# Feature attention of layer 2: how the spread queries are placed in SBUF

## The chip, the cores and the metric

The kernel runs on one core of a Trainium2 chip. Its time is the device time of one execution in microseconds; lower is better. The engines are TensorE (PE, its weight loads PEld), VectorE (DVE), ScalarE (ACT), GpSimd (POOL) and SyncE (SP), which here only issues DMA transfers.

## The reference

A model of four layers works on 16 sequences of 128 tokens with 128 features. The change is in the first half of layer 2, an attention over features: for each sequence `b` and token `t` there is a 128x128 matrix of scores between features.

```python
x = _layernorm(h)
Q_f, K_f, V_f = lin(x, W_qf, b_qf), lin(x, W_kf, b_kf), lin(x, W_vf, b_vf)
ctx_f = softmax(Q_f * K_f, axis=-1) * V_f
Q_t, K_t, V_t = lin(x, W_qt, b_qt), lin(x, W_kt, b_kt), lin(x, W_vt, b_vt)
scores_t = einsum('bti,btj->btij', Q_t, K_t)
ctx_t = einsum('btij,btj->bti', softmax(scores_t, axis=-1), V_t)
h = h + ctx_f + ctx_t
```

## The kernel before

`l2_attention` goes through 16 batches (one sequence each, `b`). A batch has 8 steps (`STEPS_B`), a step 16 tokens, and two rounds of 4 steps (`ROUNDS` = 2, index `k`). The outer product of a token's query and key is made on TensorE with the tokens on the partitions: for 32 partitions (16 tokens, each twice, once for positive and once for negative queries) the weights are the keys and the moving operand is a *spread* query, a matrix that for each of its 16 token slots (`GRP`) holds the 128 queries of that token on that token's partitions and zero elsewhere. Two partitions per token let the kernel subtract the key's maximum or minimum, whichever bounds the score.

The engines work as a pipeline, coupled by semaphores:

- GpSimd copies the tokens twice side by side (`double`, L2667), then makes the spread queries: two products (L2680, one for each round, 128x2048) of the query, repeated over the 16 slots, with a mask `hot` that is 1 or -1 on a partition's own slot and 0 elsewhere. The buffers `spread` are double by batch. On its queue, `double(b + 1)` stands before the products of batch `b`.
- TensorE projects queries and keys (`rounds`, L2575, once a batch) and the features' part (`freqs`, L2581); `args` (L2595) makes the scores of a step into two pairs of PSUM banks, `totals` (L2609) sums the exponentials into the one bank `pn`. The order is written out: `args(step + 1)`, then `totals(step)`; `rounds(b + 1)` after step 0 and `freqs(b + 1)` after step 2 of a batch. `totals` waits for `taken`, the copy of the step before out of `pn`. The scores of the next batch's first step stand ahead of the sums of step 7.
- ScalarE takes exponentials of 128x1024 (L2658), two a step.
- VectorE copies `pn` to `sums` each step (L2740). After the copy of step 1 it does `rounds(b + 1)`, which ends with `keys` (L2701) and `query` (L2703, 128x256); after step 2 `freq_out(b)` (L2718 to L2723); after step 3 `freq_low(b + 1)` (L2709 to L2713); after step 6 `finish(b - 1)`.
- SyncE loads the constants, then for each batch stores the sums of each round in four transfers (L2555) when `taken` allows, waits until they have landed, and fetches numerators and masses back in four transfers (L2563, L2565), which `finish` uses one batch later.

Of the kernel before, what the change touches and what calls it, by code (L numbers as in the profile page):

```python
# [2499 lines left out]
def l2_attention(nc, core, d):  # L2500
    W6 = 6 * D
    STEPS = B * STEPS_B
    with ExitStack() as st:
# [6 lines left out]
        with Stage(nc, "l2a") as s:  # L2510
            w, bias, bias_v = s.sb("w", [P, W6]), s.sb("bias", [P, W6]), s.sb("bias_v", [P, 1])
            hot, half = s.sb("hot", [P, GRP]), s.sb("half", [P, 3])
            columns = s.sb("columns", [P, N // QUAD * (QUAD + 1) + 32])

            def two(n, shape):
# [4 lines left out]
            query, twice = two("query", [P, ROUNDS, D]), two("twice", [P, ROUNDS, D])  # L2520
            spread = [[s.sb(f"spread{p}{r}", [P, GRP, D]) for r in range(ROUNDS)] for p in range(2)]
            linf, f, fsum, fmax = two("linf", [P, 3 * D]), two("f", [P, D]), two("fsum", [P, 1]), two("fmax", [P, 1])
# [7 lines left out]
            twice_ready = s.sem("twice_ready")  # L2530
            lin_made, lin_taken, keys_ready, query_ready, spread_ready = (s.sem(n) for n in (
                "lin_made", "lin_taken", "keys_ready", "query_ready", "spread_ready"))
            linf_made, linf_taken, f_low, f_exp = (s.sem(n) for n in ("linf_made", "linf_taken", "f_low", "f_exp"))
# [8 lines left out]
            with nc.Block() as block:  # L2542
                @block.sync
                def _(sp):
                    sp.dma_start(w[:], d["L2a_w"]).then_inc(loaded, 16)
                    sp.dma_start(bias[:], d["L2a_b"].partition_broadcast(P)).then_inc(loaded, 16)
                    sp.dma_start(bias_v[:], d["L2a_bv"]).then_inc(loaded, 16)
                    sp.dma_start(hot[:], d["L2a_hot"]).then_inc(loaded, 16)
                    sp.dma_start(half[:], d["L2a_half"]).then_inc(loaded, 16)
                    for b in range(B):  # L2550
                        p, turn = b % 2, b // 2
                        for k in range(ROUNDS):
                            sp.wait_ge(taken, STEPS_B * b + 4 * k + 4)
                            for r in range(4):
                                sp.dma_start(core.sums_scratch[b, k, r].rearrange("g a n -> a g n"),  # L2555
                                             sums[p][32 * r:32 * r + QUAD + 1, 4 * k:4 * k + 4, :]).then_inc(stored[p], 16)
                        sp.wait_ge(stored[p], 128 * (turn + 1))
                        if b >= 2:
                            sp.wait_ge(finished, b - 1)
                        for k in range(ROUNDS):  # L2560
                            part = slice(64 * k, 64 * k + 64)
                            here = core.sums_scratch[b, k]
                            sp.dma_start(num[p][part, :], bass.AP(here.tensor, here.offset, [  # L2563
                                [(QUAD + 1) * BANK, 16], [BANK + D, QUAD], [1, D]])).then_inc(fetched[p], 16)
                            sp.dma_start(mass[p][part, :], here[:, :, QUAD, :].rearrange("r g n -> (r g) n"))\  # L2565
                                .then_inc(fetched[p], 16)

                @block.tensor
                def _(pe):
# [14 lines left out]
                    def args(step):  # L2584
                        b, k, g = step // STEPS_B, step % STEPS_B // 4, step % 4
                        p = b % 2
                        if g == 0:
                            pe.wait_ge(keys_ready, b + 1)
                            pe.wait_ge(spread_ready, 2 * b + k + 1)
                        for r in range(4):  # L2590
                            pair = 2 * step + r // 2
                            if r % 2 == 0 and pair >= 3:
                                pe.wait_ge(exp_ready, pair - 2)
                            rows = slice(32 * r, 32 * r + 32)
                            mm = pe.matmul(pa[pair % 3][:, r % 2 * BANK:(r % 2 + 1) * BANK], keys[p][rows, k, :],  # L2595
                                           spread[p][k][rows, QUAD * g:QUAD * (g + 1), :].rearrange("p a i -> p (a i)"),
                                           start=True, stop=True)
# [14 lines left out]

                    pe.wait_ge(loaded, 80)
                    rounds(0)
# [18 lines left out]
                def _(act):  # L2633
                    act.wait_ge(blank, 1)
                    act.wait_ge(loaded, 80)
                    for g in range(4):
# [24 lines left out]
                def _(pool):  # L2661
# [8 lines left out]
                    double(0)  # L2670
                    pool.wait_ge(loaded, 80)
                    for b in range(B):
                        p = b % 2
                        if b + 1 < B:
                            double(b + 1)
                        pool.wait_ge(query_ready, b + 1)
                        for k in range(ROUNDS):
                            if b >= 2:
                                pool.wait_ge(args_made, 2 * (STEPS_B * (b - 2) + 4 * k + 4))
                            pool.tensor_tensor(spread[p][k][:], over_mid(query[p][:, k, :], GRP), over_last(hot[:], D),  # L2680
                                               ALU.mult).then_inc(spread_ready, 1)

                @block.vector
                def _(dve):
                    link = Link(dve, dve_step)
                    dve.memset(columns[:], 1.0).then_inc(blank, 1)
                    dve.wait_ge(loaded, 80)

                    def rounds(b):
# [12 lines left out]
                            .then_inc(keys_ready, 1)  # L2702
                        dve.tensor_scalar(query[p][:], lin[p][:, :, 0, :], half[:, 0:1], 0.0, ALU.mult, ALU.max)\  # L2703
                            .then_inc(query_ready, 1)
# [850 lines left out]
```

## Time and profile before

| | |
|---|---|
| median of 3 runs | 4259.9 us (4253.88 to 4261.9) |
| the profiled execution's own time | 4244.89 us |
| its span | 4243.1 us |
| mean granted TensorE clock over the span | 0.798 |
| TensorE busy | 2675.7 us (63%) |
| VectorE busy | 2362.1 us (56%) |
| ScalarE busy | 1302.1 us (31%) |
| GpSimd busy | 1071.3 us (25%) |
| GpSimd in L2680 | 115.5 us, 32 instructions |

The profile is that of one execution. Its span is what the instructions cover; its own time is 1.8 us longer, and lies below the three timed runs. The shares of busy time are averages over many stages that have different limits; the stage of the change runs from about 2519 us to 2985 us of the span.

### The profile page before, as it was taken

The page shows a single profiled execution, that of the slowest core. Times are in us where ns is not written, and L with a number is a line of the kernel's source. Part 1 is how long each engine was busy: PE and PEld are TensorE (multiplying, and loading weights), DVE is VectorE, ACT ScalarE, POOL GpSimd, SP SyncE. Part 2 cuts the span into 40 slices and gives each one's busy share as a digit, 9 for nine tenths or more (in the row PEclk, how much of TensorE's full clock was granted, in tenths as well). Part 3 has the DMA queues.
Part 4 walks back from the last instruction along what each step waited for, and adds up shares of the span by engine and source line. Part 5 has one row for each costly group of instructions (what it writes and reads, how often), then busy time and mean ns, then how long its engine had stood idle before and what let it go on. Part 6 is the DMA issues. An engine that isn't in the chain of part 4 may idle for free. (4 is left out here: it accounts for less than half of the span.)

```text
span 4243.1 us, 92272 instructions
## 1 busy us (share of the span) xinstructions
PE 2675.7 (63%) x36266; PEld 1909.2 (45%) x36266; DVE 2362.1 (56%) x4353; ACT 1302.1 (31%) x2944; POOL 1071.3 (25%) x1934
## 2 busy tenths in 40 slices
PE   1374738898664999994189257778263155528785
PEld 1164426666432888883088132222251022217674
DVE  2444667787454555555422236665325899955553
ACT  2232313444341222221044135556123011114342
POOL 4020202222100444441222302222120265500310
PEclk9676769999887999997599678888586577757777
DMA  1240254554002000000098000001140122101100
GB/s 33 45 123 2 90 154 123 121 139 113 23 15 77 0 0 0 0 0 3 25 303 288 27 14 16 18 17 19 66 157 6 61 93 85 79 9 38 42 4 17
DMA packets 272049, 259.28 MB, mean 61 GB/s; under 512 B 127726, under 2 KB 231094, under 8 KB 267430
## 3 DMA queue, kind: packets, MB, share of 16 engines
q1 hardware_dynamic: 263398, 238.84, 19.4%
q0 software_dynamic: 8416, 17.25, 1.2%
q8 instruction: 153, 2.51, 0.2%
q14 instruction: 82, 0.67, 0.1%
HBM read 198.34 MB, written 57.68 MB: 60 GB/s over the span
## 5 line engine op out<-in xcount | busy, mean ns | idle before, releaser
L3248 PE MATMUL p_ms_py<-s_ms_state,ident_sb 128*128 128x512 f32 x256 | 186.5, 896 | 269.7 <-DVE s_ms_state L3229 269.7
L1939 PE MATMUL p_ls_pz<-s_ls_parts,s_ls_U 128*128 128x48 bf16 x7680 | 295.9, 184 | 3.6 <-DVE s_ls_parts L2090 3.6
L3185 POOL TENSOR_TENSOR s_ms_fed<-l3a_dtu,s_ms_bn 128x2048 f32<-128x2048 f32 x32 | 206.6, 6459 | 309.2 <-DMA s_ms_cn<-bc_scratch 177.8
L3226 DVE TENSOR_TENSOR_SCAN s_ms_state<-s_ms_decay,s_ms_fed 128x2048 f32<-128x2048 f32 x32 | 270.3, 8447 | 8.5 <-POOL s_ms_fed L3185 7.4
L2658 ACT ACTIVATE s_l2a_e<-p_l2a_pa 128x1024 f32<-128x1024 f32 x256 | 247.8, 1020 | 80.2 <-PE p_l2a_pa L2595 76.0
L1939 PEld LDWEIGHTS p_ls_pz<-s_ls_parts,s_ls_U 128*128 128x128 bf16 x7680 | 246.0, 96 | 10.2 <-DVE s_ls_parts L2090 4.4
L3248 PEld LDWEIGHTS p_ms_py<-s_ms_state,ident_sb 128*128 128x128 f32 x256 | 71.9, 295 | 385.0 <-DVE s_ms_state L3229 297.8
L2609 PE MATMUL p_l2a_pn<-s_l2a_e,s_l2a_columns 128*32 128x512 f32 x1024 | 159.3, 699 | 81.6 <-DVE s_l2a_sums L2740 80.3
L2062 DVE TENSOR_REDUCE s_ls_sums<-p_ls_pz 128x128 f32<-128x384 f32 (+1 forms) x256 | 116.8, 456 | 136.7 <-PE p_ls_pz L1939 136.3
L2680 POOL TENSOR_TENSOR s_l2a_spread<-s_l2a_query,s_l2a_hot 128x2048 f32<-128x2048 f32 x32 | 115.5, 3630 | 298.2 <-DVE s_l2a_query L2703 298.2
L2595 PE MATMUL p_l2a_pa<-s_l2a_spread,s_l2a_keys 32*128 32x512 f32 x1024 | 183.9, 715 | 3.9 <-ACT s_l2a_e L2658 2.9
L2740 DVE COPY s_l2a_sums<-p_l2a_pn 128x512 f32<-128x512 f32 x128 | 88.4, 691 | 162.6 <-PE p_l2a_pn L2609 161.6
L1980 PE MATMUL p_ls_idle_bank<-s_ls_U 128*128 128x48 bf16 x5952 | 168.5, 183 | 0.0
L1939 PE MATMUL p_ls_pz<-s_ls_parts,s_ls_W 128*128 128x48 bf16 x3072 | 127.9, 184 | 59.5 <-POOL s_ls_parts L2038 59.5
L1980 PEld LDWEIGHTS p_ls_idle_bank<-s_ls_U 128*128 128x128 bf16 x5952 | 157.7, 96 | 0.0
L2002 ACT ACTIVATE s_ls_gates<-s_ls_sums 128x96 f32<-128x96 f32 (+1 forms) x256 | 67.3, 263 | 289.2 <-DVE s_ls_sums L2062 289.2
L1939 PEld LDWEIGHTS p_ls_pz<-s_ls_parts,s_ls_W 128*128 128x128 bf16 x3072 | 115.7, 96 | 73.2 <-issue 73.2
L1955 PE MATMUL p_ls_pz<-l1a_z,ident_sb 128*128 (+2 forms) x512 | 115.6, 308 | 51.3 <-DVE s_ls_U L2056 50.7
L3201 ACT ACTIVATE s_ms_decay<-l3a_dt,s_ms_a_here 128x2048 f32<-128x2048 f32 x32 | 64.0, 2001 | 273.0 <-DVE s_ms_state L3226 273.0
L2413 ACT ACTIVATE s_e_mid<-p_e_up,s_e_weights 128x128 f32<-128x128 f32 x384 | 104.7, 384 | 112.4 <-PE p_e_up L2386 112.4
L1576 DVE TENSOR_TENSOR s_dm_part<-s_dm_blocks,s_dm_Zb 128x31 f32<-128x31 f32 (+15 forms) x248 | 110.9, 447 | 44.0 <-DMA s_dm_blocks<-block_scratch 37.1
L1579 DVE TENSOR_TENSOR s_dm_Zb<-s_dm_Zb,s_dm_part 128x135 f32<-128x135 f32 (+7 forms) x240 | 124.4, 518 | 8.2
(816 smaller groups left out, 6694.5 us busy)
## 6 DMA issues: line engine op xcount, KB each, us to landing
s_e_weights<-L1f_experts SPq DMA_DIRECT2D x96, 514.0 KB, 5.1
s_e_weights<-L2f_experts SPq DMA_DIRECT2D x23, 768.0 KB, 4.4
s_ms_bn<-bc_scratch SPq DMA_DIRECT2D x16, 1024.0 KB, 4.4
s_ms_cn<-bc_scratch SPq DMA_DIRECT2D x16, 1024.0 KB, 6.5
rel_scratch<-s_pos_padded SPq DMA_DIRECT2D x16, 516.0 KB, 4.9
s_l0a_pos<-rel_scratch SPq DMA_DIRECT2D x16, 512.0 KB, 5.0
qk_scratch<-s_dp_qk SPq DMA_DIRECT2D x16, 512.0 KB, 2.9
s_dm_near<-qk_scratch SPq DMA_DIRECT2D x16, 512.0 KB, 4.7
```

The costliest lines, as they stand in the source:

```text
L1579: link(dve.tensor_tensor(Zg[:, 0:t, t:], Zg[:, 0:t, t:], here, ALU.subtract))
L1939: mm = pe.matmul(pz[l][q][:, c * 3 * B:(c + 1) * 3 * B], w(c), x, start=False, stop=(i == len(terms) - 1), skip_group_check=True)
L1955: pe.matmul(pz[l][q][:, 0:chunks[l] * 3 * B].rearrange("p (c s b) -> p s c b", s=3, b=B)[:, 0], core.ident[:], z[l][:, bass.ds(t * 4 * n[l ...
L1980: pe.matmul(idle_bank[:, 0:3 * B], U1[:, 0, 0:P], U1[:, 0, 0:3 * B], start=True, stop=True)
L2062: dve.tensor_reduce(sums[l][:].rearrange("p (c b) -> p c b", b=B), pz[l][q][:, 0:chunks[l] * 3 * B].rearrange("p (c s b) -> p c b s", s=3, ...
L2595: mm = pe.matmul(pa[pair % 3][:, r % 2 * BANK:(r % 2 + 1) * BANK], keys[p][rows, k, :], spread[p][k][rows, QUAD * g:QUAD * (g + 1), :].rea ...
L2609: mm = pe.matmul(pn[32 * r:32 * r + 32, :], columns[:, at:at + 32], e[pair % 4][:, r % 2 * BANK:(r % 2 + 1) * BANK], start=True, stop=True)
L2658: act.activation(e[pair % 4][:], pa[pair % 3][:], ACT.Exp).then_inc(exp_ready, 1)
L2680: pool.tensor_tensor(spread[p][k][:], over_mid(query[p][:, k, :], GRP), over_last(hot[:], D), ALU.mult).then_inc(spread_ready, 1)
L3185: pool.tensor_tensor(fed[c][:], dtu[:, c, :], bn[p][:], ALU.mult).then_inc(fed_ready[c], 1)
L3226: dve.tensor_tensor_scan(state[c][:], decay[c][:], fed[c][:], 0.0, ALU.mult, ALU.add)\
L3248: mm = pe.matmul(py[c][:, part], core.ident[:], state[c][:, part], start=first, stop=True, skip_group_check=True)
```

## The change

The spread queries are no longer computed. GpSimd clears both `spread` buffers once at the start, and for each batch SyncE copies the queries into their slots with 16 transfers within SBUF, one for each slot `n`: from the 8 partitions `n`, `n + 16`, ... of `query` to the slot `n` of the same partitions in `spread`, both rounds at once, 2 x 512 bytes a partition, 8 KB a transfer. The zeros around them stay from the clearing. Since the sign that the mask carried is gone with it, VectorE multiplies the query once more by the sign (a second instruction, linked to the first), and waits before it until the transfers from the same buffer two batches ago have landed. `place(b + 1)` stands on SyncE's queue ahead of the stores of batch `b`. TensorE waits for all 16 transfers before the first scores of a round; before, it waited for the product of its own round. The load of `hot` goes. GpSimd keeps only the clearing and the doubled copies.

```diff
-            spread = [[s.sb(f"spread{p}{r}", [P, GRP, D]) for r in range(ROUNDS)] for p in range(2)]
+            spread = two("spread", [P, ROUNDS, GRP, D])
...
-                    sp.dma_start(hot[:], d["L2a_hot"]).then_inc(loaded, 16)
                     sp.dma_start(half[:], d["L2a_half"]).then_inc(loaded, 16)
+                    def place(b):
+                        sp.wait_ge(query_ready, b + 1)
+                        if b >= 2:
+                            sp.wait_ge(args_made, 2 * STEPS_B * (b - 1))
+                        else:
+                            sp.wait_ge(spread_clear, 2)
+                        for n in range(GRP):
+                            sp.dma_start(spread[b % 2][n:P:GRP, :, n, :], query[b % 2][n:P:GRP, :, :])\
+                                .then_inc(spread_in[b % 2], 16)
+
+                    place(0)
                     for b in range(B):
                         p, turn = b % 2, b // 2
+                        if b + 1 < B:
+                            place(b + 1)
...
-                            pe.wait_ge(spread_ready, 2 * b + k + 1)
+                            pe.wait_ge(spread_in[p], 16 * GRP * (b // 2 + 1))
...
                     double(0)
-                    pool.wait_ge(loaded, 80)
-                    for b in range(B):
-                        p = b % 2
-                        if b + 1 < B:
-                            double(b + 1)
-                        pool.wait_ge(query_ready, b + 1)
-                        for k in range(ROUNDS):
-                            if b >= 2:
-                                pool.wait_ge(args_made, 2 * (STEPS_B * (b - 2) + 4 * k + 4))
-                            pool.tensor_tensor(spread[p][k][:], over_mid(query[p][:, k, :], GRP), over_last(hot[:], D),
-                                               ALU.mult).then_inc(spread_ready, 1)
+                    for p in range(2):
+                        pool.memset(spread[p][:], 0.0).then_inc(spread_clear, 1)
+                    for b in range(1, B):
+                        double(b)
...
-                        dve.tensor_scalar(query[p][:], lin[p][:, :, 0, :], half[:, 0:1], 0.0, ALU.mult, ALU.max)\
+                        if b >= 2:
+                            dve.wait_ge(spread_in[p], 16 * GRP * (b // 2))
+                        link(dve.tensor_scalar(query[p][:], lin[p][:, :, 0, :], half[:, 0:1], 0.0, ALU.mult, ALU.max))
+                        dve.tensor_scalar(query[p][:], query[p][:], half[:, 0:1], None, ALU.mult)\
                             .then_inc(query_ready, 1)
```

## Rows read from the trace of the kernel before

**Rows 1.** One line, L2723: ns least/median/most, first and last start.

```profile
L2723 DVE TENSOR_TENSOR resid<-resid,s_l2a_f x16: 292/3579/3580, 2551.4 to 2964.7; 128x128 f32<-128x128 f32 x16
```

**Rows 2.** Waits, 2500 to 3020 us: who waited for whom, total, times, longest.

```profile
PE p_l2a_pn L2609 <- DVE s_l2a_sums L2740: 80.3, 15, 5.4
```

**Rows 3.** Instructions in order of time, one batch: start us, duration us.

```profile
2657.89 0.35 DVE L2703 TENSOR_SCALAR s_l2a_query<-s_l2a_lin,s_l2a_half 128x256 f32<-128x256 f32 x1
2658.16 0.69 DVE L2740 COPY s_l2a_sums<-p_l2a_pn 128x512 f32<-128x512 f32 x1
2658.32 7.22 POOL L2680 TENSOR_TENSOR s_l2a_spread<-s_l2a_query,s_l2a_hot 128x2048 f32<-128x2048 f32 x2 [19.92 <-DVE s_l2a_query L2703]
...
2659.27 2.81 DVE L2720 SCALAR_TENSOR_TENSOR s_l2a_f<-s_l2a_f,s_l2a_fsum,s_l2a_linf 128x128 f32<-128x128 f32 x1
...
2662.11 3.58 DVE L2723 TENSOR_TENSOR resid<-resid,s_l2a_f 128x128 f32<-128x128 f32 x1
...
2665.73 0.69 DVE L2740 COPY s_l2a_sums<-p_l2a_pn 128x512 f32<-128x512 f32 x1
...
2666.47 1.93 PE L2609 MATMUL p_l2a_pn<-s_l2a_e,s_l2a_columns 128*32 128x512 f32 x8 [5.35 <-DVE s_l2a_sums L2740]
...
2667.57 0.29 DVE L2713 TENSOR_SCALAR s_l2a_f<-s_l2a_f,s_l2a_fmax 128x128 f32<-128x128 f32 x1
...
2668.34 2.90 PE L2595 MATMUL p_l2a_pa<-s_l2a_spread,s_l2a_keys 32*128 32x512 f32 x8
...
2673.72 1.06 PE L2609 MATMUL p_l2a_pn<-s_l2a_e,s_l2a_columns 128*32 128x512 f32 x8
...
2674.72 1.31 PE L2595 MATMUL p_l2a_pa<-s_l2a_spread,s_l2a_keys 32*128 32x512 f32 x8
...
2677.09 0.69 DVE L2740 COPY s_l2a_sums<-p_l2a_pn 128x512 f32<-128x512 f32 x1
...
2685.38 0.35 DVE L2703 TENSOR_SCALAR s_l2a_query<-s_l2a_lin,s_l2a_half 128x256 f32<-128x256 f32 x1
```

**Rows 4.** Instructions in order of time, VectorE in the last batch.

```profile
2964.28 0.35 DVE L2720 SCALAR_TENSOR_TENSOR s_l2a_f<-s_l2a_f,s_l2a_fsum,s_l2a_linf 128x128 f32<-128x128 f32 x1
...
2967.47 0.69 DVE L2740 COPY s_l2a_sums<-p_l2a_pn 128x512 f32<-128x512 f32 x1 [1.31 <-PE p_l2a_pn L2609]
...
2973.95 0.69 DVE L2740 COPY s_l2a_sums<-p_l2a_pn 128x512 f32<-128x512 f32 x1
```

**Rows 5.** Stretches: us, busy PE, PEld, DVE, ACT, POOL, PEclk, DMA share, GB/s.

```profile
2666.00:2671.00 5.00, 4.53 (x16) 1.20 (x16) 2.44 (x6) 2.67 (x4) 0.07 (x1) 0.50 0.19 32
2673.00:2685.00 12.00, 12.00 (x86) 3.35 (x78) 6.58 (x13) 9.43 (x10) 0.00 (x0) 1.00 0.10 18
```

**Rows 6.** One tile, the query, made in L2703.

```profile
L2703 DVE TENSOR_SCALAR s_l2a_query<-s_l2a_lin,s_l2a_half x16: 346/348/349, 2528.1 to 2937.4; 128x256 f32<-128x256 f32 x16
```

**Rows 7.** One line, the stores of the sums: ns of issue least/median/most.

```profile
L2555 SPq DMA_DIRECT2D sums_scratch<-s_l2a_sums x128: 250/458/1247, 2555.7 to 2976.0; - x128
```

**Rows 8.** One line, the fetches of the masses L2565: issue to landing.

```profile
DMA to landing us min/median/max: 2.0/2.1/3.0
```

**Rows 9.** SyncE's queue in order of time, two batches: start us, duration us.

```profile
2677.81 2.55 SPq L2555 DMA_DIRECT2D sums_scratch<-s_l2a_sums  x4
2683.41 0.45 SPq L2563 DMA_DIRECT2D s_l2a_num<-sums_scratch  x1
...
2685.19 0.59 SPq L2565 DMA_DIRECT2D s_l2a_mass<-sums_scratch  x1
...
2694.57 1.92 SPq L2555 DMA_DIRECT2D sums_scratch<-s_l2a_sums  x2
```

**Rows 10.** One line, a memset of GpSimd in another stage: ns least/median/most.

```profile
L1533 POOL MEMSET s_dm_raw<- x2: 947/950/952, 544.9 to 545.8; 128x1024 f32 x2
```

**Rows 11.** ScalarE in order of time, the stage's first exponentials of scores.

```profile
2536.08 2.83 ACT L2658 ACTIVATE s_l2a_e<-p_l2a_pa 128x1024 f32<-128x1024 f32 x3
```

**Rows 12.** GpSimd in order of time, the stage's first instructions.

```profile
2518.93 0.52 POOL L2667 COPY s_l2a_twice<-l2a_uT 128x128 f32<-128x128 f32 x2 [125.71 <-POOLq L59]
```

More of the change, by code:

```diff
@@ L2511, in l2_attention @@
             w, bias, bias_v = s.sb("w", [P, W6]), s.sb("bias", [P, W6]), s.sb("bias_v", [P, 1])
-            hot, half = s.sb("hot", [P, GRP]), s.sb("half", [P, 3])
+            half = s.sb("half", [P, 3])
             columns = s.sb("columns", [P, N // QUAD * (QUAD + 1) + 32])
@@ L2530, in l2_attention @@
             twice_ready = s.sem("twice_ready")
-            lin_made, lin_taken, keys_ready, query_ready, spread_ready = (s.sem(n) for n in (
-                "lin_made", "lin_taken", "keys_ready", "query_ready", "spread_ready"))
+            lin_made, lin_taken, keys_ready, query_ready = (s.sem(n) for n in (
+                "lin_made", "lin_taken", "keys_ready", "query_ready"))
+            spread_clear, spread_in = s.sem("spread_clear"), s.pair("spread_in")
             linf_made, linf_taken, f_low, f_exp = (s.sem(n) for n in ("linf_made", "linf_taken", "f_low", "f_exp"))
@@ L2595, in args @@
                             mm = pe.matmul(pa[pair % 3][:, r % 2 * BANK:(r % 2 + 1) * BANK], keys[p][rows, k, :],
-                                           spread[p][k][rows, QUAD * g:QUAD * (g + 1), :].rearrange("p a i -> p (a i)"),
+                                           spread[p][rows, k, QUAD * g:QUAD * (g + 1), :].rearrange("p a i -> p (a i)"),
                                            start=True, stop=True)
@@ L2611, in totals @@
                         mm.then_inc(sums_made, 1)
-                    pe.wait_ge(loaded, 80)
+                    pe.wait_ge(loaded, 64)
                     rounds(0)
@@ L2634, in _ @@
                     act.wait_ge(blank, 1)
-                    act.wait_ge(loaded, 80)
+                    act.wait_ge(loaded, 64)
                     for g in range(4):
@@ L2686, in _ @@
                     dve.memset(columns[:], 1.0).then_inc(blank, 1)
-                    dve.wait_ge(loaded, 80)
+                    dve.wait_ge(loaded, 64)
                     def rounds(b):
```

## The prediction

> **What bounds the kernel now.** One core runs a long chain of stages and the change touches one of them, so I read that stage alone: the lines that are long for their size, the waits there, one batch in order of time, the last batch, then SyncE's own queue. L2723 adds a 128x128 tile and takes 3579 ns in the median, 292 at the least, with the last batch's start the last of its 16 [rows 1]. The waits show what such instructions cost: TensorE sat idle before L2609 for 80.3 us in 15 pieces, ended by VectorE's copy L2740 [rows 2]. One batch shows why [rows 3]. The two GpSimd products L2680 run from 2658.32 for 7.22 us. L2720 starts inside the first and ends with it (2662.08); L2723 starts next and ends (2665.69) where the second ends, at 2665.54, within the looseness of GpSimd's records. Only then does the copy of step 3 run (2665.73), 7.57 us after that of step 2 (2658.16), and TensorE, which may not refill the bank before it, restarts at 2666.47. In the last batch GpSimd multiplies nothing, and L2720 takes 0.35 us, L2723 its 0.29 [rows 1, 4]. So the products, hidden as work, hold VectorE, and VectorE holds the path in 15 of 16 batches.
>
> The stall has a second price. Behind it the granted clock is 0.50 (the 1.2 GHz level) in 2666 to 2671 us, against 1.00 (2.4 GHz) in 2673 to 2685 [rows 5], and a group of matmuls of L2609 lasts 1.93 us instead of 1.06, one of L2595 2.90 instead of 1.31 [rows 3]. Away from the stall TensorE bounds the stage: it is busy 12.00 of 12.00 us in 2673 to 2685 [rows 5].
>
> **Removed: the 32 products.** Queries are made (L2703) at 2657.9 and, ten batches on, at 2937.4 [rows 3, 6]: 27.9 us a batch. The batch of rows 3 has 2685.38 - 2657.89 = 27.5 us. I rebuild it without the hold. From the copy of step 2 to that of step 7 it takes 2677.09 - 2658.16 = 18.93 us. New: step 2 to 3 is what VectorE does there, 2659.27 - 2658.16 = 1.11 us up to L2720, then 0.35 + 0.29 and gaps [rows 1, 3, 4], 1.9 us; step 3 to 4 likewise, 2667.57 + 0.29 - 2665.73 = 2.13 us and the next gap, 2.3 us; the other three steps go at TensorE's pace in the last batch, (2973.95 - 2967.47) / 3 = 2.16 us each, 6.5 us [rows 4]. Sum 10.7 us. The rest of the batch, 8.6 us, stays: period 19.3 us, 8.6 less than the mean of 27.9. About 5.7 of this (2.81 + 3.58 - 0.35 - 0.29) is the hold, the rest the clock.
>
> **Added on VectorE: a second product of the queries.** It has the form of L2703, 348 ns [rows 6], and sits before the copy of step 2, for which TensorE waits; with the link between the two I put 0.4 us on the path. Its wait is for transfers of two batches earlier, long landed. Period 19.7 us, saving 8.2 us in each of 15 batches, 123 us. Eight steps at 2.16 us and the projections (half a step's work each) leave TensorE hardly any idle time in 19.7 us, so no more is to be had.
>
> **Added on SyncE: sixteen transfers a batch.** They start when the query is ready (Q, 2658.24 in rows 3, then 0.4 later) and all must land before TensorE's first scores for the next batch, which are at 2674.72 in rows 3 and, rebuilt, 1.9 + 2.3 + 2 x 2.16 - 0.1 = 8.4 us after Q. Needed are 16 issues and the landing of the last, 2.1 us in the median of the fetches L2565 [rows 8]; I take 2.0, their least. No row has an issue of this shape (8 partitions, 16 runs of 512 B, 8 KB). The nearest is the store L2555 (5 partitions, 20 runs of 2 KB): least 250 ns, median 458, most 1247 [rows 7]. Four in a row take 2.55 us, of which the third and fourth 1.92 [rows 9], so the first two go at 0.32 us each. The bounds: 0.30 us from start to start below (the least, and a gap of 0.05), 0.64 for fetches above (0.59 and a gap), and 1.25 if the slowing of the fourth store carries over. I take 0.35, near the first two stores, since their count of runs is the nearest: 5.6 + 2.0 = 7.6 us against 8.4, hidden with 0.8 us to spare. At 0.48 they are 9.7 - 8.4 = 1.3 us late, at 0.64 they are 3.8.
>
> Does the slowing carry over? By bytes, 40 KB in 1.25 us is 0.25 us for 8 KB, below the issue itself; by transfers it is 1.25 each. Bytes are likelier, since a store and a new transfer differ in little else. The Trainium skill (SBUF — State Buffer, "Door 1: The DMA port swizzle") lets four neighbouring partitions share one port of 27.2 GB/s; by it an estimate for 32 KB of a store is 1.2 us, beside the row's 1.25, while the new transfers, spread over more ports, would need 0.1. Another page of the Trainium skill speaks against the change (DMA: Bandwidth & Descriptors, "Anatomy of one DMA"): a transfer pays about 2.0 us whatever its size. If sixteen paid it in turn, an estimate would be 32 us a batch and a kernel near 4500 us; the trace agrees on the 2.0, but not on the turn: four stores are issued in 2.55 us and the fetch that waits for all starts 3.05 us later [rows 9].
>
> Behind them on SyncE stand the stores of the batch: the first four lose nothing, since the last four wait for step 7 anyway. In rows 3 and 9 the scores are at 2674.72, these stores from 2677.81, landed by 2683.41, fetches issued by 2685.78: 11.1 us after the scores. The next query is ready 11.4 us after them (11.0, and 0.4). So SyncE is free 0.3 us before it is needed; lateness of up to 1 us more would eat the spare 0.8.
>
> **Moved at the start.** GpSimd clears 2 x 4096 columns. At 0.95 us for 1024 [rows 10] that is 7.6 us, from 2519.4, where the first doubled tile ends [rows 12], to 2527.0: before the first query, 2528.5 [rows 6] and 0.4. At the pace of the product (3.61 us for 2048 columns [rows 3]) it would end at 2533.9. The first scores then come at 2528.9 + 7.6 = 2536.5 and the first exponential about 1 us later, where it ran at 2536.08 [rows 11]: a loss of 1 us, 6 by the slow clearing. The later doubled tiles (L2667) are made earlier and nobody waits for them; one load of a constant goes.
>
> **Sum.** -123 + 1 = -122 us. The profiled execution took 4244.9 us (span 4243.1 and 1.8 around it) and would take 4123; it is 15 us below the median of the runs, 4259.9, from which I forecast 4138 us.
>
> **Rivals.**
> 1. The transfers are hidden: 4138. For it, the first two stores. Chance 0.60.
> 2. SyncE paces them at 0.48 to 0.64 us: 1.3 to 3.8 us late in 15 batches, 20 to 57 us given back, 4158 to 4195. At the upper end TensorE idles long enough that its clock may fall, 0.87 + 1.59 = 2.5 us a batch, 37 us more, 4232. For it, the store's median and the fetches; against it, those have more runs or more bytes. Chance 0.22.
> 3. Only the hold goes and the slow clock stays: the idle time of 80.3 less 6 and 1, 73 us, 4187. Against it, 1.00 wherever TensorE is not stalled [rows 5]. Chance 0.07.
> 4. Slower: each transfer to few partitions holds SyncE 1.25 us whatever its bytes. Then 20.0 + 2.0 = 22.0 us, 13.6 late, 5.4 a batch more than saved: 4342. It decides from (8.2 + 8.4 - 2.0) / 16 = 0.91 us each. Chance 0.08.
> 5. No change: L2720 and L2723 are long for another cause than L2680, and only 1 to 6 us come: 4261 to 4266. The last batch speaks against it. Chance 0.03.
>
> **Numbers.** 4138 us. Downwards the range takes in a batch 0.8 us better, 4126; upwards rival 3 and most of rival 2, 4210; the likeliest case alone has 4126 to 4150. A measurement of this kernel tells 0.2%, 8.5 us, from no change. Faster 0.60 + 0.22 + 0.07 = 0.89, within 0.2% 0.03, slower 0.08.
>
> **What the profile will show.** Right: the counterparts of L2720 and L2723 at 0.35 and 0.29 us in all 16 batches; no 5 us before the matmuls of L2609; a clock of 1.00 in steady batches; queries 19.7 us apart; sixteen issues within 5.6 us; scores that wait for no transfer. Wrong: scores that wait over 1 us a batch for the transfers, issues of 0.45 us and longer, or transfers that start late because SyncE is still fetching.

## The result and the profile after

The changed kernel took 4212.0 us (median of 4 runs, 4207.0 to 4220.0) against 4260.9 us before (4 runs, 4253.9 to 4264.3): ratio 0.989, interval 0.987 to 0.991. It is faster, by 49 us, where 122 were forecast; 4212 lies 2 us above the upper end of the range. The profiled execution took 4214.8 us (span 4213.0).

I read the stage alone. From SyncE's load of the stage's bias to the start of the last reciprocal of a mass it takes 464.8 us before (2519.3 to 2984.1) and 412.6 after (2523.6 to 2936.2): 52.2 less, beside 49 between the medians. The two profiled executions themselves differ by only 30 us (spans 4243.1 and 4213.0), since the parts outside the stage took 22 us longer after: 4.3 ahead of it, 17.8 behind it. No part of the change touches them; the part behind the stage takes 1259 us in the profile before, 1277 in the one after, and 1267 to 1272 in those of e1 to e7, e9 and e10.

One batch after, in order of time (start us, duration us), answering to [rows 3]; the last line is the next batch's query:

```profile
2654.69 0.35 DVE L2712 TENSOR_SCALAR s_l2a_query<-s_l2a_query,s_l2a_half 128x256 f32<-128x256 f32 x1
2654.96 0.68 DVE L2749 COPY s_l2a_sums<-p_l2a_pn 128x512 f32<-128x512 f32 x1
...
2656.07 0.35 DVE L2729 SCALAR_TENSOR_TENSOR s_l2a_f<-s_l2a_f,s_l2a_fsum,s_l2a_linf 128x128 f32<-128x128 f32 x1
2656.46 0.29 DVE L2732 TENSOR_TENSOR resid<-resid,s_l2a_f 128x128 f32<-128x128 f32 x1
...
2656.90 0.69 DVE L2749 COPY s_l2a_sums<-p_l2a_pn 128x512 f32<-128x512 f32 x1
...
2659.06 0.31 ACT L2659 ACTIVATE s_l2a_f<-s_l2a_f 128x128 f32<-128x128 f32 x1 [1.79 <-DVE s_l2a_f L2722]
...
2666.57 1.14 PE L2608 MATMUL p_l2a_pa<-s_l2a_spread,s_l2a_keys 32*128 32x512 f32 x8 [2.05 <-issue]
...
2677.61 0.35 DVE L2712 TENSOR_SCALAR s_l2a_query<-s_l2a_query,s_l2a_half 128x256 f32<-128x256 f32 x1
```

The hold is gone: L2729 takes 0.35 us where L2720 took 2.81, L2732 0.29 where L2723 took 3.58 [rows 3], and the copy of step 3 comes 1.94 us after that of step 2 instead of 7.57 (1.9 was forecast). But the first scores for the next batch (L2608) start 2666.57 - 2655.04 = 11.5 us after the query is ready, not 8.4, and TensorE sat idle for 2.05 us before them. The view puts such waits down to "issue", since it sees no releaser. SyncE's queue shows what they wait for:

```profile
2655.07 10.33 SPq L2557 DMA_DIRECT2D s_l2a_spread<-s_l2a_query  x16
2665.44 6.81 SPq L2568 DMA_DIRECT2D sums_scratch<-s_l2a_sums  x8
2674.79 0.52 SPq L2576 DMA_DIRECT2D s_l2a_num<-sums_scratch  x1
...
2676.61 0.60 SPq L2578 DMA_DIRECT2D s_l2a_mass<-sums_scratch  x1
2677.99 10.32 SPq L2557 DMA_DIRECT2D s_l2a_spread<-s_l2a_query  x16
```

Sixteen issues take 10.33 us, 0.645 each from start to start, and the last ends at 2665.40, 1.17 us before the scores. By line (ns least/median/most), and the clearing beside it:

```profile
L2557 SPq DMA_DIRECT2D s_l2a_spread<-s_l2a_query x256: 599/599/898, 2533.9 to 2903.3; - x128
...
L2685 POOL MEMSET s_l2a_spread<- x2: 3501/3502/3504, 2523.7 to 2527.1; 128x4096 f32 x2
```

In the waits of the stage (who waited for whom, total us, times, longest) the counterpart of the line of [rows 2] has shrunk from 80.3 to 6.0 us, and others have come up:

```profile
PE p_l2a_pa L2608 <- issue: 31.8, 15, 2.4
...
ACT s_l2a_f L2659 <- DVE s_l2a_f L2722: 27.1, 16, 1.8
...
PE p_l2a_pa L2608 <- DMA s_l2a_spread<-s_l2a_query: 9.7, 1, 9.7
...
PE p_l2a_pn L2622 <- DVE s_l2a_sums L2749: 6.0, 15, 0.4
```

Last, stretches around two such waits (columns as in [rows 5]). Behind the one at 2664.5 the clock stays at 1.00; behind the next, 23 us later, it falls to 0.58, with no more idle time in front of it than before. Of the 15 such waits (1.96 to 2.40 us) nine end in first scores that take 1.69 to 2.09 us instead of 1.14:

```profile
2667.00:2672.00 5.00, 5.00 (x40) 1.54 (x32) 1.38 (x2) 3.88 (x4) 0.00 (x0) 1.00 0.26 43
...
2686.00:2690.00 4.00, 1.96 (x19) 0.50 (x16) 2.27 (x5) 1.94 (x2) 0.00 (x0) 0.99 0.10 20
2690.00:2694.00 4.00, 4.00 (x24) 0.68 (x16) 0.69 (x1) 1.94 (x2) 0.00 (x0) 0.58 0.21 35
```

Batches follow each other at 23.8 us on average ((2893.16 - 2559.73) / 14 between the second query and the last), 27.9 before, 19.7 forecast. A batch in which the clock doesn't fall takes 22.92 us (2654.69 to 2677.61), one in which it does 24.33 (2677.61 to 2701.94). The ledger of the stage: 14 batches at 4.1 us saved, -57; from the stage's start to the second query 36.5 us instead of 28.2, +8.3; behind the last query 42.7 instead of 46.3, -3.6. Together -52.

### The profile page after: what moved, and what is told of

Read it like the earlier page. It is cut to its first block and busy times, and to the rows that moved or that the text cites. A ratio compares the mean times of both kernels' runs of the same rounds, so it can differ in the third digit from the quotient of the medians.

```text
span 4213.0 us, 92515 instructions
## 1 busy us (share of the span) xinstructions
PE 2672.8 (63%) x36266; PEld 1918.1 (46%) x36266; DVE 2277.3 (54%) x4369; ACT 1300.5 (31%) x2944; POOL 961.7 (23%) x1904
## 5 line engine op out<-in xcount | busy, mean ns | idle before, releaser
L2608 PE MATMUL p_l2a_pa<-s_l2a_spread,s_l2a_keys 32*128 32x512 f32 x1024 | 177.5, 678 | 48.2 <-issue 31.8
L2622 PE MATMUL p_l2a_pn<-s_l2a_e,s_l2a_columns 128*32 128x512 f32 x1024 | 143.8, 635 | 7.1 <-DVE s_l2a_sums L2749 6.0
L2608 PEld LDWEIGHTS p_l2a_pa<-s_l2a_spread,s_l2a_keys 32*128 32x128 f32 x1024 | 51.6, 193 | 163.5 <-issue 97.4
```

The lines of the kernel that those rows point to most:

```text
L2622: mm = pe.matmul(pn[32 * r:32 * r + 32, :], columns[:, at:at + 32], e[pair % 4][:, r % 2 * BANK:(r % 2 + 1) * BANK], start=True, stop=True)
```

## The experiments

The theory after the result (A): the hold is gone as forecast, and what is missing comes from the sixteen issues at 0.60 us instead of 0.30; SyncE's order and place in time are otherwise right. Its rivals: (B) the hold's removal was never worth 8.6 us a batch, and the rest is bound by something else; (C) the landing, not the issue, makes the scores late. Ratios are to the kernel before, in runs on the same chip.

**e1, no transfers from the third batch on.** `spread` keeps what the first two batches put there, so the scores of 14 batches use old queries; the waits of TensorE and VectorE for transfers ask for those first ones only.

```diff
 def place(b):
     sp.wait_ge(query_ready, b + 1)
+    if b >= 2:
+        return
```

> The changed kernel with the sixteen transfers of the first two batches only; later batches reuse those spread queries, so the attention of batches 2 to 15 is computed from stale queries. Theory A (SyncE's pace makes the scores late: 16 x 0.645 us and 1.2 us of landing put them 11.5 us after the query is ready, where the rebuilt batch wants them after 8.4, and the clock falls behind some of these waits): the wait of the scores goes, queries come 19.7 us apart instead of 23.8, 4.1 x 14 = 57 us less, about 4155 us. Theory B (the rebuilt batch of 19.7 us was wrong, TensorE and VectorE need more than 22): queries stay above 22 us apart and the time above 4185 us.

Measured: 4158.3 us, ratio 0.977 (0.975 to 0.979). The period is 20.8 us (the stores below, 2641.70 to 2662.50), the stage 369.1 us, the clock 1.00 throughout. SyncE's queue, then the wait that is left:

```profile
2641.70 12.39 SPq L2570 DMA_DIRECT2D sums_scratch<-s_l2a_sums  x8
...
2662.50 2.56 SPq L2570 DMA_DIRECT2D sums_scratch<-s_l2a_sums  x4
```

```profile
2663.89 0.31 ACT L2661 ACTIVATE s_l2a_f<-s_l2a_f 128x128 f32<-128x128 f32 x1 [1.79 <-DVE s_l2a_f L2724]
```

Of the 70 us between forecast and result (stage: 122 less 52) the transfers and their lateness carry 43.5 (412.6 - 369.1), as (A) has it. But 20.8 is not 19.7: 1.1 us a batch has another cause. ScalarE stands 1.79 us before the exponential of the frequencies, which VectorE's L2724 now releases later than ScalarE reaches it, and ScalarE's exponentials of scores are queued behind it. That is a small (B).

**e5, the same without that wait.** To e1 is added that ScalarE takes the frequencies' exponential four steps later, at step 1 of their own batch instead of step 5 of the one before.

```diff
-if step % STEPS_B == 5 and b + 1 < B:
-    freq(b + 1)
+if step % STEPS_B == 1 and b >= 1:
+    freq(b)
```

> The kernel without the transfers of batches 2 to 15 (their attention is computed from stale spread queries), and ScalarE's small exponential of the features' part taken from ahead of step 5 to step 1 of the next batch. With the transfers left out alone, queries came 20.8 us apart, not 19.7. Theory A (the 1.1 us are ScalarE's: its queue stops 1.8 us before step 5 until VectorE's L2722 is done, which the stall of the old kernel had covered): they now come 19.7 us apart and the time is 4158 - 15 = 4143 us. Rival (the second product of the queries costs more than 0.4 us, or VectorE is late in steps 2 to 4): 20.8 us and 4158 us stay.

Measured: 4149.4 us, 0.976 (0.974 to 0.977). Period 19.4 us, stage 352.3, 16.8 less than e1. The ratios of the two runs overlap, so it is the stage that shows the gain, not the whole time. The wait went from 27.0 us in 16 pieces to this:

```profile
ACT s_l2a_f L2661 <- DVE s_l2a_f L2724: 0.2, 1, 0.2
```

So without transfers and without this wait the batch takes 19.4 us beside the forecast 19.7: the rebuilt batch was right but for a queue of ScalarE that I had not followed.

**e6, the change itself with e5's move.** If the transfers end the wait, moving ScalarE's work can't help.

> The changed kernel, all transfers in place, with the same move of ScalarE's exponential. Theory A: the scores wait for the sixteenth transfer, 11.5 us after the query, whatever ScalarE does in between, so its 1.8 us are covered by that wait: 4212 us, within 4 us. Rival (the two delays add up): 4212 - 15 = 4197 us.

Measured: 4220.4 us, 0.992 (0.990 to 0.994); no gain, as expected. The loss was not expected: the stage takes 426.1 us, 13.5 more than after. The scores still start 11.5 us after the query (2658.74 to 2670.26). ScalarE's wait went from 27.1 us to 0.2, and the idle time before the scores grew by 21.0, from 31.8 us to this:

```profile
PE p_l2a_pa L2608 <- issue: 52.8, 15, 4.2
```

The transfers set the pace; ScalarE's 1.1 us are covered by them and cost nothing in the changed kernel. The idle pieces are longer (3.3 to 4.2 us), the first scores behind them are slow in 12 of 15 instead of 9, and the mean granted clock of the steady part (2600 to 2880 us) is 0.92 instead of 0.96. That this is the whole of the 13.5 us is argued only.

**e2, a semaphore for each group of four slots.** The scores of step `g` need only the four slots of that step; TensorE waits for these instead of for all sixteen.

```diff
-pe.wait_ge(spread_in[p], 16 * GRP * (b // 2 + 1))
+if k == 0:
+    pe.wait_ge(spread_in[g][p], 16 * QUAD * (b // 2 + 1))
```

> The changed kernel, with one pair of semaphores for every four slots, so that the scores of a step wait only for the four transfers that they read. Theory A: the first four have landed 4 x 0.645 + 1.2 = 3.8 us after the query, so no score waits for transfers, and the stage's start is about 7 us earlier. But SyncE's own loop then sets the pace: 10.3 (transfers) + 2.6 + 2.6 (stores) + 3.0 (landing) + 2.5 (fetches) = 21.0 us a batch, 23.8 before: 2.8 x 14 + 7 = 46 us less, about 4166 us. Theory B: the wait for the last transfer was not what held the scores; queries stay 23.8 us apart, and only the start gains, about 4205 us.

Measured: 4173.1 us, 0.981 (0.979 to 0.982), clock 1.00. The scores no longer wait for the last transfer. SyncE's rounds come 21.9 us apart from the second batch on, and its own work is the whole of that. The queries come 20.8 us apart for the next six batches, as in e1, until SyncE has fallen behind by what the separate waits allow; then they follow it (21.5 us on the mean of 14). One round of SyncE:

```profile
2656.98 10.32 SPq L2557 DMA_DIRECT2D s_l2a_spread<-s_l2a_query  x16
2667.34 5.86 SPq L2568 DMA_DIRECT2D sums_scratch<-s_l2a_sums  x8
2676.37 0.52 SPq L2576 DMA_DIRECT2D s_l2a_num<-sums_scratch  x1
...
2678.20 0.60 SPq L2578 DMA_DIRECT2D s_l2a_mass<-sums_scratch  x1
2678.89 10.32 SPq L2557 DMA_DIRECT2D s_l2a_spread<-s_l2a_query  x16
```

10.3 of issues, 5.9 of stores, 3.2 for the last of them to land, 2.4 of fetches: 21.8 us. In the changed kernel, too, SyncE was free only 0.3 us before the next query (2654.73 and 2655.04), and in the two batches after that 0.8 and 0.5.

**e7, two queues.** To e2 with e5's move: SyncE issues slots 0 to 7, GpSimd 8 to 15.

```diff
-for n in range(GRP):
+for n in range(GRP // 2):
     sp.dma_start(spread[b % 2][n:P:GRP, :, n, :], query[b % 2][n:P:GRP, :, :])
...
+for n in range(GRP // 2, GRP):
+    pool.dma_start(spread[b % 2][n:P:GRP, :, n, :], query[b % 2][n:P:GRP, :, :])
```

> Waits for four slots at a time, as in the run with step waits, ScalarE's exponential moved, and the last eight of the sixteen transfers issued by GpSimd, which is idle. Theory A (SyncE's serial issue was the bound with step waits, 21.9 us a batch): SyncE now needs 5.2 + 5.2 + 3.0 + 2.5 = 16 us a batch, and TensorE is the bound at 19.7 us: 4143 - 7 (an earlier start) = 4136 us. Rival (GpSimd's transfers are issued more slowly or land later than the steps want them, or share the engines' time with SyncE's): the third and fourth group of slots make steps 2 and 3 wait, 21 us a batch or more, 4160 us or above.

Measured: 4131.1 us, 0.971 (0.969 to 0.973), period 19.4, stage 337.0. The time is that of the forecast, 4138: the transfers do hide, once each queue carries eight. The run changes three things at once. By e1 and e5, 1.4 us of the period's fall from 21.9 to 19.4 are ScalarE's move (20.8 to 19.4), which shows only when SyncE is out of the way, and 1.1 the second queue; e2 with the move alone wasn't run. By line:

```profile
L2557 SPq DMA_DIRECT2D s_l2a_spread<-s_l2a_query x128: 599/600/758, 2541.1 to 2835.4; - x128
...
L2694 POOL DMA_DIRECT2D s_l2a_spread<-s_l2a_query x128: 549/593/654, 2541.7 to 2834.9; - x128
```

Two engines issue at 0.6 us each at the same time, so the price is the issuing engine's, not that of a resource they share.

**e3, one run of 1 KB instead of two of 512 B.** `spread` is laid out so that a slot's two rounds are neighbours. It asks whether the number of runs sets the issue, on which my 0.35 rested.

```diff
-spread = two("spread", [P, ROUNDS, GRP, D])
+spread = two("spread", [P, GRP, ROUNDS, D])
...
-sp.dma_start(spread[b % 2][n:P:GRP, :, n, :], query[b % 2][n:P:GRP, :, :])
+sp.dma_start(spread[b % 2][n:P:GRP, n, :, :], query[b % 2][n:P:GRP, :, :])
```

> The changed kernel with the two rounds of a slot side by side in spread, so that a transfer writes one run of 1 KB for each partition instead of two of 512 B, and is 8 runs instead of 16. If the 0.60 us of an issue comes from the number of runs or from the destination's extra dimension, it falls, to 0.33 us (what contiguous loads take) at best: scores 6.5 us after the query, no wait, 19.7 us a batch, about 4150 us. If it comes from both ends being in SBUF or from the partitions being 16 apart, it stays 0.60 us and the time stays at 4212 us.

Measured: 4182.2 us, 0.983 (0.981 to 0.985), between the two expectations. Half the runs, and the issue goes only from 599 to 557:

```profile
L2557 SPq DMA_DIRECT2D s_l2a_spread<-s_l2a_query x256: 557/557/714, 2527.8 to 2876.5; - x128
```

Sixteen now take 9.66 us, 0.67 less, and the time falls by 30 us (22.4 in the stage, 390.2). The period is 22.3 us in all batches but one. The clock of the steady part rises from 0.96 to 0.99: the waits are 1.3 to 1.8 us instead of 2.0 to 2.4, and none of the 15 ends in slow scores, where nine did. So the count of runs is not the price, and 0.67 us less lateness gave 1.5 us a batch, in part by the clock.

**e8, probes of the issue.** The change's kernel with a second pair of buffers, `dead`, that nobody reads: in place of the sixteen transfers stand sixteen of other shapes, so that scores see only the cleared buffer. It ran once.

```diff
+for n in (0, 1, 2):      # 8 partitions 16 apart, in SBUF -> the same, as in the change
+    sp.dma_start(to[n:P:GRP, :, n, :], of[n:P:GRP, :, :])
+for n in (3, 4, 5):      # 8 neighbouring partitions, SBUF -> SBUF
+    sp.dma_start(to[8 * n:8 * n + 8, :, n, :], of[8 * n:8 * n + 8, :, :])
+for n in (6, 7, 8):      # DRAM -> 8 neighbouring partitions
+    sp.dma_start(to[8 * n:8 * n + 8, :, n, :], rows[0:8, 0:2 * D])
+for n in (9, 10, 11):    # as the first, one run of 512 B
+for n in (12, 13):       # all 128 partitions, SBUF -> SBUF, 256 runs
+for n in (14, 15):       # DRAM -> 128 partitions
```

> One look at what an issue costs SyncE by its shape. The spread queries stay zero (the attention is left out in effect); the sixteen transfers of a batch go to spare buffers in six shapes. As in the change (8 partitions 16 apart, 2 runs each, SBUF to SBUF): 0.60 us. Theory P (the partitions' distance): 8 neighbouring partitions take 0.35 us, all else as before. Theory S (both ends in SBUF): 8 neighbouring partitions from DRAM take 0.35 us, from SBUF 0.60. Theory R (the runs): one run a partition takes 0.56 as measured with one run of 1 KB, and all 128 partitions with 256 runs take 1.0 us or more. Theory F (a fixed cost for any transfer that is not one block on both sides): 0.55 to 0.60 us for all of these, 128 partitions too.

Measured by line, in that order:

```profile
L2560 SPq DMA_DIRECT2D s_l2a_dead<-s_l2a_query x48: 599/655/764, 2530.8 to 2898.2; - x48
L2562 SPq DMA_DIRECT2D s_l2a_dead<-s_l2a_query x48: 685/719/767, 2532.9 to 2900.4; - x48
L2564 SPq DMA_DIRECT2D s_l2a_dead<-L2a_w x48: 278/299/804, 2535.2 to 2902.0; - x48
L2567 SPq DMA_DIRECT2D s_l2a_dead<-s_l2a_query x48: 557/597/635, 2536.4 to 2903.6; - x48
L2569 SPq DMA_DIRECT2D s_l2a_dead<-s_l2a_query x32: 635/654/690, 2538.3 to 2904.9; - x32
L2571 SPq DMA_DIRECT2D s_l2a_dead<-L2a_w x32: 437/528/617, 2539.7 to 2906.3; - x32
```

From DRAM to 8 partitions the transfer costs 0.30 us, to 128 of them 0.53; within SBUF it is 0.60 to 0.72, whatever the partitions, bytes and runs. The first shape is that of the change and has 0.655 in the median here against 0.599 there, so what stands around it on the queue moves an issue by some 0.06. From this I concluded that both ends in SBUF make the price. The next run took that at its word.

**e9, the query goes through DRAM.** One store of the query to DRAM, then sixteen transfers from there.

```diff
+sp.dma_start(core.query_scratch[b], query[b % 2][:]).then_inc(query_out, 16)
+sp.wait_ge(query_out, 16 * (b + 1))
 for n in range(GRP):
-    sp.dma_start(spread[b % 2][n:P:GRP, :, n, :], query[b % 2][n:P:GRP, :, :])
+    sp.dma_start(spread[b % 2][n:P:GRP, :, n, :], core.query_scratch[b, n:P:GRP])
```

> The changed kernel with the query first stored to a buffer in DRAM by one transfer, and the sixteen transfers reading from there. The probe gave 0.30 us an issue with a DRAM source against 0.60 to 0.72 with both ends in SBUF. Theory S (the issue is dear because both ends are in SBUF): 0.35 + 2.0 us for the way out, then 16 x 0.34 = 5.4 us, then 1.5 to 2.0 of landing: scores 9.3 to 9.8 us after the query instead of 11.5, where ScalarE's wait has them at 9.4 anyway. 2 us less a batch and a clock that falls less often: 2 x 14 to 3 x 14 us, 4170 to 4184 us. Rival (something else in the chain from query to scores holds, or the extra landing costs more than the issues save): 4212 us or above.

Measured: 4248.5 us, 0.999 (0.997 to 1.000), a miss of some 65 us; period 26.5, clock of the steady part 0.91. The issues did not get cheap:

```profile
L2559 SPq DMA_DIRECT2D s_l2a_spread<-query_scratch x256: 567/567/732, 2530.0 to 2936.1; - x128
```

16 of them take 9.79 us, and the detour puts 1.7 us in front: the scores start 12.9 us after the query (2661.96 to 2674.85), 1.4 later than in the change, and 12 of 15 first groups are slow. "Both ends in SBUF" fell as the only cause. The probe had changed two things at once: its DRAM transfer also went to neighbouring partitions.

**e11, the probe again, one thing at a time.** As e8, with these shapes:

```diff
+for n in (0, 1, 2):      # DRAM rows side by side -> partitions 16 apart
+for n in (3, 4, 5):      # DRAM rows 16 apart -> neighbouring partitions
+for n in (6, 7, 8):      # SBUF, 16 apart -> neighbouring
+for n in (9, 10, 11):    # SBUF, neighbouring -> 16 apart
+for n in (12, 13):       # control: DRAM side by side -> neighbouring
+for n in (14, 15):       # SBUF, 16 apart -> DRAM
```

> A second look at the cost of an issue, since sixteen transfers out of DRAM still took 0.57 us each. The spread queries stay zero (the attention is left out in effect); the transfers go to spare buffers, 8 KB each, two runs of 512 B for each of 8 partitions or rows. Theory D (a destination with partitions 16 apart costs 0.57 us whatever the source, neighbouring partitions from DRAM 0.30): rows side by side in DRAM to partitions 16 apart take 0.57, rows 16 apart in DRAM to neighbouring partitions 0.30, SBUF apart to SBUF neighbours 0.7, a store from partitions 16 apart to DRAM 0.57. Theory E (a distance on either side, or an SBUF source, costs): rows apart to neighbours 0.57 too. Control, rows side by side to neighbours: 0.30.

Measured by line, in that order:

```profile
L2561 SPq DMA_DIRECT2D s_l2a_dead<-L2a_w x48: 588/619/1102, 2525.0 to 2860.7; - x48
L2564 SPq DMA_DIRECT2D s_l2a_dead<-L2a_w x48: 283/300/473, 2527.1 to 2862.2; - x48
L2567 SPq DMA_DIRECT2D s_l2a_dead<-s_l2a_query x48: 616/660/692, 2528.3 to 2863.9; - x48
L2569 SPq DMA_DIRECT2D s_l2a_dead<-s_l2a_query x48: 597/622/642, 2530.4 to 2865.9; - x48
L2571 SPq DMA_DIRECT2D s_l2a_dead<-L2a_w x32: 293/380/473, 2532.3 to 2867.1; - x32
L2574 SPq DMA_DIRECT2D query_scratch<-s_l2a_query x32: 579/602/625, 2533.2 to 2868.1; - x32
```

Cheap (0.30 us; the control of the same kind has 0.29 at the least, 0.38 in the median) is, of these shapes, only a transfer between DRAM and neighbouring partitions; how far apart the rows in DRAM lie is nothing. Partitions 16 apart, at either end, cost about 0.6 even against DRAM, and so do both ends in SBUF, even with neighbouring partitions at both. The two don't add up. The store of [rows 7] writes from 5 neighbouring partitions to DRAM, and its least of 250 ns is of the cheap kind: it was the nearest row by count of partitions and of runs, and the wrong one by the ends. The probes show what a shape costs, not why.

**e4, the other way to lose the hold.** The kernel before, with GpSimd's products kept. VectorE's frequency work is moved to steps at which the products have ended, with the closing of the sums (`finish`) one step later and ScalarE's exponential moved as in e5; the lines below show VectorE's part.

```diff
-if g == 2:
+if g == 5:
     freq_out(b)
-if g == 3 and b + 1 < B:
+if g == 6 and b + 1 < B:
     freq_low(b + 1)
-if g == 6 and b >= 1:
+if g == 7 and b >= 1:
     finish(b - 1)
```

> The kernel before the change, GpSimd's products kept, with VectorE's small instructions moved out of their way: freq_out from after step 2 to after step 5, freq_low from after step 3 to after step 6, finish from after step 6 to after step 7, and ScalarE's exponential for them to step 1 of the next batch. Theory A (VectorE is stopped by the products only in instructions that read and write SBUF alone, and the copies out of PSUM run beside them): the products end 7.2 us after the query, the scores want them after 8.4, nothing waits, 19.3 us a batch instead of 27.9, 8.6 x 15 = 129 us less than the kernel before, about 4131 us. Rival (whatever VectorE does in those 7.2 us is held, or the products themselves become the bound): copies of the sums last several us or scores wait, and the time stays at 4212 or above.

Measured: 4128.9 us, 0.969 (0.966 to 0.971): 83 us faster than the change, with period 19.1, stage 333.9, clock 1.00 in 2600 to 2820 us. Beside it the 19.4 us of e5 and e7, which have the second product of the queries, put that product at 0.3 us (0.4 was forecast). One batch, in order of time:

```profile
2648.84 0.68 DVE L2740 COPY s_l2a_sums<-p_l2a_pn 128x512 f32<-128x512 f32 x1
2649.00 7.17 POOL L2680 TENSOR_TENSOR s_l2a_spread<-s_l2a_query,s_l2a_hot 128x2048 f32<-128x2048 f32 x2 [11.41 <-DVE s_l2a_query L2703]
...
2650.70 0.69 DVE L2740 COPY s_l2a_sums<-p_l2a_pn 128x512 f32<-128x512 f32 x1 [1.19 <-PE p_l2a_pn L2609]
...
2656.12 0.43 DVE L2720 SCALAR_TENSOR_TENSOR s_l2a_f<-s_l2a_f,s_l2a_fsum,s_l2a_linf 128x128 f32<-128x128 f32 x1
...
2656.59 0.29 DVE L2723 TENSOR_TENSOR resid<-resid,s_l2a_f 128x128 f32<-128x128 f32 x1
```

The products run as long as ever, and VectorE's copies out of PSUM run beside them at 0.69 us, unheld. What was held are two instructions that work on SBUF alone, and after the products they take 0.43 and 0.29.

**e10, half of e4.** In the kernel before, only the closing of the frequencies (L2720, L2723) is moved to step 5; the next batch's low part (L2711 to L2713) stays at step 3.

> The kernel before the change with freq_out alone moved to after step 5; freq_low stays after step 3, inside the stretch of GpSimd's products. Theory A (VectorE is held in every instruction that works on SBUF alone with two inputs or in a fast form, whichever function it is in): L2711 waits for the end of the first product and L2713 for that of the second, 7.2 us after the query; the copy of step 4 comes 3.2 us late, 22.5 to 24 us a batch: 4260 - 15 x (27.9 - 23.3) = 4191 us. Rival (only L2720 and L2723, with core.h or the shares among their operands, are held): L2711 and L2713 take 0.3 us and the time is that of the run with both functions moved, 4131 us.

Measured: 4232.7 us, 0.995 (0.993 to 0.997), period 26.7, between 25.4 and 27.1 from batch to batch. I had expected 4191 and a period of 22.5 to 24, with 4131 for the rival in which all of the hold goes. The hold moved to the instructions that now run beside the products:

```profile
2656.40 0.86 DVE L2711 TENSOR_TENSOR s_l2a_f<-s_l2a_linf 128x128 f32<-128x128 f32 x1
2657.29 0.28 DVE L2712 TENSOR_REDUCE s_l2a_fmax<-s_l2a_f 128x1 f32<-128x128 f32 x1
2657.61 3.19 DVE L2713 TENSOR_SCALAR s_l2a_f<-s_l2a_f,s_l2a_fmax 128x128 f32<-128x128 f32 x1
2660.73 0.68 DVE L2740 COPY s_l2a_sums<-p_l2a_pn 128x512 f32<-128x512 f32 x1
2660.84 0.31 ACT L2646 ACTIVATE s_l2a_f<-s_l2a_f 128x128 f32<-128x128 f32 x1 [4.80 <-DVE s_l2a_f L2713]
```

L2713 takes 3.19 us where it took 0.29 [rows 3]; the reduce between is not held. The mechanism is the expected one, the size is not: ScalarE, which runs in order, stands 4.8 us for L2713 (75.5 us in 16 pieces), its exponentials with it, TensorE waits for ScalarE 3.7 us a batch (59.3 in 16), and the clock of the steady part is 0.88. In the kernel before, where L2720 and L2723 hold up L2713 behind them, the same wait of ScalarE was longer still, 6.8 us (108.6 in 16). So half a reorder gives up 2 us of ScalarE's wait and keeps the rest; how the 7.6 us over e4's period divide between waits and clock was not measured.

## Why the prediction was wrong, step by step

- **The hold.** Right. 5.7 us of a batch were VectorE waiting out GpSimd's products; after the change the two instructions take 0.35 and 0.29 us, in e4 they do so without the change, and e10 moves the hold to other instructions. The Trainium skill (SBUF — State Buffer, "Who interferes with whom") has VectorE and GpSimd share a port that one holds until its instruction ends; the traces agree (a 3.58 us L2723 ends with a product, a 0.29 us one where there is none).
- **Period without transfers, 19.7 us.** Nearly right: 19.4 in e5, 19.1 in e4 (which has no second product of the queries), but 20.8 in e1. What I left out is ScalarE's order: relieved of the hold, TensorE and VectorE run up to the point at which ScalarE waits 1.79 us for L2724. The trace before held the clue, ScalarE's 108.6 us for the same instruction. In the change this is hidden under a longer wait.
- **The failed step: "I take 0.35, near the first two stores, since their count of runs is the nearest".** It measured 0.645 from start to start, my upper bound. Runs hardly set the issue (e3, e8: 8, 16 and 256 runs at 0.56, 0.60 and 0.65); the two ends do. 16 x 0.645 + 1.2 of landing is 11.5 us after the query against the 8.4 I had, 3.1 late: 1.1 of it would have been ScalarE's anyway, 2.05 TensorE stands idle. Rival 2 with 0.64 is the one that came true, and I gave it a chance of 0.22 only. The upper bound was right by luck: it came from the fetches at 0.59, which go from DRAM to 64 neighbouring partitions and match the new transfers in neither end.
- **Landing, 2.0 us.** The last of the sixteen was there 1.2 us after its issue ended. Sixteen transfers did not pay their latency in turn, and rival (C) falls with it, since the landing was shorter than forecast.
- **The clock.** The steps behind late scores ran at 0.58 in some batches, though TensorE was idle for only 2 us. I had let it fall only at the upper end of rival 2. It costs 1.4 us in such a batch (24.33 - 22.92), 1.0 on the mean (23.8 - 22.9), as nine slow ones of 15 make 0.9. Together 3.1 + 1.0 = 4.1 us a batch, 57 us in 14.
- **Start, 1 us.** It was +8.3 to the second query. The clearing was cheaper than forecast (3.50 us for 4096 columns, 7.0 in all, done at 2530.6), but the first sixteen issues take 10.4 us instead of 5.6, the first scores wait 9.67 us for them, and the first exponential runs 24.4 us behind the first doubled tile instead of 17.1. Gap: 7.3 us, of which the issues are 4.8; the rest was not taken apart.
- **The end.** I counted 15 batches at 8.2 us; the fifteenth is in the stretch behind the last query, which gave 3.6. Gap: 4.6 us.
- **SyncE free 0.3 us before it is needed.** Right in size (0.3, 0.8 and 0.5 us in three batches), with luck, since the batch had become 4 us longer and so had the round of SyncE; e2 shows the queue full.
- **Sum.** -122 + 57 + 7.3 + 4.6 = -53 us, beside -52 in the stage and -49 between the medians.
- **Rivals 3, 4 and 5** fell: the clock is 1.00 in e1, where the scores don't wait, no issue took 1.25 us, and L2720's long time was the product's.

Open: why a wait of 2 us lowers the clock in one batch and not in the one before it. The runs show only that shorter waits let it fall less often and longer ones more: in 0 of 15 batches at 1.3 to 1.8 us (e3), 9 at 2.0 to 2.4 (the change), 12 at 3.3 to 4.2 (e6). Open too is why an issue costs what its ends make it cost.

## What to carry to other kernels

Before you price many small transfers, find a row whose two ends match (which memory, neighbouring or scattered partitions, and how many), not one with a like count of runs, and multiply by the issuing engine's time before you look at landing. When one engine's long instruction holds another's short ones, first see whether the short ones can be put where nothing runs beside them: here that reorder alone gave 129 us (4258.0 on its chip before) and replacing the work 49. After removing a stall, walk each in-order queue again, since the next wait in line was already there.

## What the runs showed of the hardware

- SyncE's time for one issue, for 8 partitions where nothing else is said: 0.30 us from DRAM to neighbouring partitions (0.53 for 128), 0.57 to 0.62 between DRAM and partitions 16 apart, 0.60 to 0.72 within SBUF, 128 partitions too; one run a partition instead of two saves 0.04 (1 KB, e3; 512 B has the same least of 0.557). GpSimd issues the same transfers at 0.59, beside SyncE.
- Beside a GpSimd product on SBUF, three forms of VectorE's instructions on SBUF (L2720, L2723, L2713) take 2.8 to 3.6 us instead of 0.3; its copies out of PSUM (0.69) and a reduce (0.28) don't change.
- GpSimd's memset took 0.855 ns a column at 4096 columns (3502 ns), 0.928 at 1024 (950 ns [rows 10]).
- TensorE's first scores behind an idle piece of 2.0 us ran at a granted clock of 1.00 in one batch and 0.58 in the next; behind 1.3 to 1.8 us they were slow in none of 15 (e3).
